# Edge blocks of 128 instead of 256 in a graph-attention and expert kernel, with the scaling of gathered rows split over two engines

### What does this kernel compute?

```python
feat_all = jnp.einsum('ni,rhid->rnhd', inputs, conv_weights)
feat_src_e = feat_all[edge_type, edge_src]
feat_dst_e = feat_all[edge_type, edge_dst]
el = jnp.sum(feat_src_e * attn_l[edge_type], axis=-1)
er = jnp.sum(feat_dst_e * attn_r[edge_type], axis=-1)
e = jax.nn.leaky_relu(el + er, negative_slope=LEAKY_SLOPE)
m = jax.ops.segment_max(e, edge_dst, num_segments=N_NODES)
ex = jnp.exp(e - m[edge_dst])
denom = jax.ops.segment_sum(ex, edge_dst, num_segments=N_NODES)
alpha = ex / denom[edge_dst]
h = jax.ops.segment_sum(alpha[..., None] * feat_src_e, edge_dst, num_segments=N_NODES)
```

### What was edited?

A block is 128 edges, so a pair is one unit; there are 967 pairs, padded to 968, and a group holds 32 pairs. Every unit is summed alone and added to the accumulator alone. The groups are one of 8 units, 29 of 32, one of 20 and one of 12; before they were one of 8, 30 of 32 and one of 28. In every full group of the loop ScalarE scales quads 5, 6 and 7, in halves between its copies; VectorE scales quad 0 at once and quads 1 to 4 tile by tile, each tile behind an addition. The additions of quads 4 and 5 move ahead of the chain of maxima and of the shifts. The table of pairs is computed in two halves in the node stage, as 1024 columns do not fit one PSUM bank.

```diff
-BLK = 2
+BLK = 1
 EBLOCKS = -(-N_EDGES // (BLK * UNIT))
 CHUNK_ROWS = (EBLOCKS + 1) * BLK
 PAIRS = EBLOCKS + TILES - 1
-GB = 16
+GB = 32
 GU = GB * BLK
-SIZES = [4] + [GB] * ((PAIRS - 18) // GB) + [14]
+SIZES = [8] + [GB] * ((PAIRS + 1 - 40) // GB) + [20, 12]
...
+        ACT_Q = (5, 6, 7)
...
         def by_act(g, j):
-            return isinstance(g, int) and (g, j) in ACT_AT
+            if isinstance(g, int) and (g == 0 or g >= LAST2):
+                return (g, j) in ACT_AT
+            return j in ACT_Q
...
-                def add(g, j, r, into):
+                def add(g, j, r, into, beside=None):
                     if j >= quads(g):
+                        if beside:
+                            scale(*beside)
                         return
                     for b in range(PQ * j, PQ * j + PQ):
                         dve.wait_ge(sum_ready, pairs_before(g) + b + 1)
                         dve.tensor_tensor(into[b % PQ], into[b % PQ], psP[:, bank(g, b, r), 0:FW], ALU.add).then_inc(sum_used, 1)
+                        if beside:
+                            scale_tile(*beside, b % PQ)
                         dve.wait_ge(sum_used, pairs_before(g) + b + 1)
+
+                def scale_tile(g, r, j, k):
+                    if j >= quads(g) or by_act(g, j):
+                        return
+                    u = j * QUAD + k
+                    feat = gath[:, r, u, 0:D].rearrange("p (h d) -> p h d", h=HEADS)
+                    alpha = psA[:, r * P + u * HEADS:r * P + (u + 1) * HEADS]
+                    ins = dve.tensor_tensor(feat, feat, alpha.unsqueeze(2).to_broadcast([P, HEADS, HD]), ALU.mult)
+                    if k == QUAD - 1:
+                        ins.then_inc(scaled, 1)
...
-                    add(a, 2, ra, sums2)
-                    scale(a, ra, 4)
+                    add(a, 2, ra, sums2, (a, ra, 4))
 
                     chunk_maxima(g, r)
                     add(a, 3, ra, sums3)
                     scale(a, ra, 5)
                     sums4, sums5 = load_tiles(a, 4)
+                    add(a, 4, ra, sums4)
 
                     chain_maxima(g)
                     if there(g + 1):
                         pick_right(g + 1, rn, 0)
-                    add(a, 4, ra, sums4)
                     scale(a, ra, 6)
                     scale(a, ra, 7)
+                    add(a, 5, ra, sums5)
                     sums6, sums7 = load_tiles(a, 6)
 
                     shifts(g, r)
-                    add(a, 5, ra, sums5)
                     add(a, 6, ra, sums6)
...
-                    add(a, 7, ra, sums7)
+                    add(a, 7, ra, sums7, (g, r, 1))
                     carry_over(g, sums0[0])
-                    scale(g, r, 1)
...
-                    add(g, 0, r, sums0)
-                    scale(g, r, 2)
+                    add(g, 0, r, sums0, (g, r, 2))
...
-                    add(g, 1, r, sums1)
-                    scale(g, r, 3)
+                    add(g, 1, r, sums1, (g, r, 3))
...
-                def scale(g, r, j):
-
-                    for u in range(j * QUAD, (j + 1) * QUAD):
+                def scale(g, r, j, halves=(0, 1)):
+
+                    half = QUAD // 2
+                    for u in range(j * QUAD + halves[0] * half, j * QUAD + (halves[-1] + 1) * half):
                         for h in range(HEADS):
                             feat = gath[:, r, u, h * HD:(h + 1) * HD]
                             ins = act.activation(feat, feat, ACT.Copy, scale=gath[:, r, u, D + h:D + h + 1])
-                    ins.then_inc(scaled_act, 1)
+                    if halves[-1] == 1:
+                        ins.then_inc(scaled_act, 1)
...
+                        if s < 2 and (not isinstance(g, int) or 0 < g - 1 < LAST2):
+                            scale(g - 1, (r - 1) % GBUFS, 7, (s,))
+                        if s >= 4 and (not isinstance(g, int) or 0 < g < LAST2):
+                            if s == 4:
+                                act.wait_ge(exp_ready, g + 1)
+                            scale(g, r, s // 2 + 3, (s % 2,))
```

More of the change, by code:

```diff
@@ L55 @@
 BASES = [sum(SIZES[:g]) for g in range(GROUPS)]
-assert sum(SIZES) == PAIRS and all(n % 2 == 0 and 0 < n <= GB for n in SIZES)
+assert sum(SIZES) == PAIRS + 1 and all(n % 4 == 0 and 0 < n <= GB for n in SIZES)
 QUAD = 4
+ROW_AT = 32
 BIG = 1.0e38
@@ L133, in pair_numbers @@
     for g in range(GROUPS):
-        n[g, :SIZES[g]] = BASES[g] + np.arange(SIZES[g])
-    return np.broadcast_to(n.reshape(1, GROUPS * GB), (TILES - 1, GROUPS * GB))
+        n[g, :SIZES[g]] = np.minimum(BASES[g] + np.arange(SIZES[g]), PAIRS)
+    return np.broadcast_to(n.reshape(1, GROUPS * GB), (ROW_AT + 1, GROUPS * GB))
 class Chain:
@@ L263, in node_stage @@
         stair = t("stair", [steps, 1])
-        numbers = t("numbers", [steps, GROUPS * GB])
+        numbers = t("numbers", [ROW_AT + 1, GROUPS * GB])
         passed = t("passed", [steps, GROUPS * GB])
-        at_pair = t("at_pair", [P, GROUPS, GB])
-        row = t("row", [1, GROUPS * GB])
+        at_pair = t("at_pair", [P, GROUPS // 2, GB])
+        row = t("row", [ROW_AT + 1, GROUPS // 2 * GB])
         meta = t("meta_n", [P, 2, 3 * UNIT], I32)
@@ L272, in node_stage @@
         psW = ctx.enter_context(nc.psum_tensor("psW", [P, 512], F32))
-        assert GROUPS * GB <= 512
+        PLACE = GROUPS // 2
+        assert 2 * PLACE == GROUPS and PLACE * GB <= 512
         cst_in, attn_in, last_in = sem("cst_in"), sem("attn_in"), sem("last_in")
@@ L290, in node_stage @@
         pairs_ready = sem("pairs_ready")
+        psW_read = sem("psW_read")
         counts_ready, counted, passed_ready, placed = sem("counts_ready"), sem("counted"), sem("passed_ready"), sem("placed")
@@ L373, in _ @@
                         if i + 5 == COLUMNS[0]:
-                            sp.wait_ge(pairs_ready, 1)
+                            sp.wait_ge(pairs_ready, 2)
                         if g >= 2 and part == 0:
@@ L432, in pass_pairs @@
                     step(dve.tensor_tensor(stair[:], psW[0:steps, 0:1], cst[0:steps, C_NUMBER:C_NUMBER + 1], ALU.add))
[L433 to L441, removed]
+                    dve.tensor_scalar(passed[:], numbers[0:steps], stair[:], None, ALU.is_gt).then_inc(passed_ready, 1)
@@ new lines, in place_pairs @@
+                def place_pairs(half):
+                    here = slice(half * PLACE * GB, (half + 1) * PLACE * GB)
+                    groups = slice(half * PLACE, (half + 1) * PLACE)
+                    dve.wait_ge(placed, half + 1)
+                    flat = sb["pair_tile"][:].rearrange("p g b -> p (g b)")[:, here]
+                    dve.tensor_copy(flat, psW[0:1, 0:PLACE * GB])
+                    dve.tensor_tensor(row[ROW_AT:], numbers[ROW_AT:, here], psW[ROW_AT:ROW_AT + 1, 0:PLACE * GB], ALU.subtract)
+                    step(dve.tensor_tensor(at_pair[:], psW[:, 0:PLACE * GB].rearrange("p (g b) -> p g b", b=GB),
+                                           cst[:, C_MASKB:C_MASKB + GB].unsqueeze(1).to_broadcast([P, PLACE, GB]), ALU.mult))
+                    dve.sem_inc(psW_read, 1)
+                    dve.tensor_scalar(sb["pair_row"][:].rearrange("p g b -> p (g b)")[:, here], row[ROW_AT:], float(BLK * HEADS), None,
@@ L442, in place_pairs @@
                                       ALU.mult).then_inc(pairs_ready, 1)
[L443 to L446, removed]
+                    step(dve.tensor_reduce(sb["tile_of"][:, groups], at_pair[:], AX.X, ALU.add))
@@ L448, in rows_of @@
+                    step(dve.tensor_scalar(sb["tile_off"][:, groups], sb["tile_of"][:, groups], -float(P), None, ALU.mult))
                 def rows_of(g):
@@ L520, in _ @@
                     if i == PLAN0 + 1:
-                        place_pairs()
+                        place_pairs(0)
+                    if i == PLAN0 + 3:
+                        place_pairs(1)
                     if i in COLUMNS:
@@ L621, in _ @@
                         pe.wait_ge(passed_ready, 1)
-                        pe.matmul(psW[:, 0:GROUPS * GB], ones[0:steps, :], passed[:], start=True, stop=True).then_inc(placed, 1)
+                        pe.matmul(psW[:, 0:PLACE * GB], ones[0:steps, :], passed[:, 0:PLACE * GB], start=True, stop=True).then_inc(placed, 1)
+                    if i == PLAN0 + 2:
+                        pe.wait_ge(psW_read, 1)
+                        pe.matmul(psW[:, 0:PLACE * GB], ones[0:steps, :], passed[:, PLACE * GB:], start=True, stop=True).then_inc(placed, 1)
 def edge_stage(nc, sb, edges, feats, xb, wr, br):
@@ L743, in edge_stage, with act_scaled @@
         ACT_SCALES = [(LAST2, j) for j in range(3, SIZES[LAST2] // PQ)] + [(LAST, j) for j in range(2, SIZES[LAST] // PQ, 2)]
-        ACT_AT = {quad: n + 1 for n, quad in enumerate(ACT_SCALES)}
+        ACT_Q = (5, 6, 7)
+        ACT_AT = {quad: n + 1 + (LAST2 - 1) * len(ACT_Q) for n, quad in enumerate(ACT_SCALES)}
         def by_act(g, j):
-            return isinstance(g, int) and (g, j) in ACT_AT
```

(21 more changed lines are left out.)

### Where does the old version spend its time?

The page is one execution under the profiler, slowest core; times in us unless marked ns, Lnnn a source line. Parts: engine busy times, 40 slices in busy tenths (PEclk is TensorE's granted clock), DMA queues, the critical chain, the costliest instruction groups (busy, mean ns, idle before and its releaser), DMA issues. The chain is left out here.

```text
span 2465.7 us, 34365 instructions
## 1 busy us (share of the span) xinstructions
PE 1904.3 (77%) x9138; PEld 1603.9 (65%) x9139; DVE 1129.6 (46%) x3075; ACT 864.2 (35%) x2347; POOL 1142.7 (46%) x1164
## 2 busy tenths in 40 slices
PE   8999143777776787778766787677787689999998
PEld 7887133556655665666655565466666578999887
DVE  5332022556555565556554665556567632211211
ACT  2222132343433333334333343343446532222221
POOL 4000744656665566666565666556640453222222
PEclk9999555777777777777677777777788689999999
DMA  6443422333333333333333333333322777887774
GB/s 238 186 170 145 110 59 70 93 87 88 90 87 86 88 93 91 92 91 88 87 91 87 88 89 88 88 86 88 90 60 77 255 256 213 254 240 248 244 234 104
DMA packets 121155, 315.49 MB, mean 128 GB/s; under 512 B 27047, under 2 KB 71335, under 8 KB 106180
## 3 DMA queue, kind: packets, MB, share of 16 engines
q0 software_dynamic: 60192, 149.24, 23.2%
q1 hardware_dynamic: 60836, 164.88, 19.4%
HBM read 257.36 MB, written 57.71 MB: 128 GB/s over the span
## 5 line engine op out<-in xcount | busy, mean ns | idle before, releaser
L787 POOL DMA_INDIRECT gath<-feats,idxT x996 | 951.3, 955 | 815.8 <-issue 274.5
L1137 PE MATMUL psP<-gath,hot 128*128 128x260 f32 x1992 | 670.2, 490 | 91.5 <-issue 52.3
L1137 PEld LDWEIGHTS psP<-gath,hot 128*128 128x128 f32 x1992 | 460.4, 243 | 195.3 <-issue 111.9
L1034 ACT COPY hotT<-psOT 128x512 f32<-128x512 f32 x249 | 144.4, 580 | 890.9 <-remote 706.5
L1096 PE MATMUL psOT<-cst,hot 128*128 128x128 f32 x996 | 205.2, 343 | 308.4 <-ACT hotT L1034 198.4
L1096 PEld LDWEIGHTS psOT<-cst,hot 128*128 128x128 f32 x996 | 152.1, 179 | 362.8 <-issue 323.8
L1121 PEld LDWEIGHTS psE<-er,hotT 128*128 128x128 f32 x1992 | 313.7, 238 | 48.2 <-issue 44.5
L1121 PE MATMUL psE<-er,hotT 128*128 x1992 | 310.9, 307 | 33.1 <-DVE er_e L818 28.1
L903 DVE TENSOR_TENSOR acc<-acc,psP 128x260 f32 x498 | 211.0, 424 | 266.0 <-remote 120.7
L1024 ACT ACTIVATE hot<-cst,ndlT 128x128 f32<-128x128 f32 x996 | 317.4, 393 | 4.7 <-PEq L325 4.7
L894 DVE TENSOR_TENSOR gath<-gath,psA 128x1024 f32<-128x1024 f32 x241 | 291.5, 1220 | 10.1 <-ACT gath L1062 2.5
(11 more groups left out here) (232 smaller groups left out, 1181.4 us busy)
## 6 DMA issues: line engine op xcount, KB each, us to landing
w1buf<-in_experts SPq DMA_DIRECT2D x43, 1030.0 KB
w2buf<-in_experts SPq DMA_DIRECT2D x43, 1024.0 KB
feats<-frow SPq DMA_DIRECT2D x29, 1040.0 KB, 3.9
gath<-feats,idxT POOLq DMA_INDIRECT x996
meta<-in_edges SPq DMA_DIRECT2D x464, 12.0 KB
acc<-slots_x SPq DMA_DIRECT2D x23, 258.0 KB
gath<-in_b SPq DMA_DIRECT2D x43, 128.0 KB
acc<-slots_x SPq DMA_DIRECT2D x20, 129.0 KB
```

The source lines that it names most:

```text
L787: pool.indirect_dma_start(gath[:, r, u], None, feats, bass.IndirectOffsetOnAxis(ap=idxT[:, r, u:u + 1], axis=0)).then_inc(gath_in[r], 16)
L1034: act.copy(hotT[:, j % 2], psOT[:]).then_inc(hotT_copied, 1)
L1137: ins = pe.matmul(psP[:, bank(g, b, r), 0:FW], hot[:, r, u], gath[:, r, u], start=u % BLK == 0, stop=u % BLK == BLK - 1)
```

### How long did it take before?

| | before |
|---|---|
| time, median of 3 runs | 2467.76 us |
| profiled execution, its own time | 2467.49 us |
| its span | 2465.7 us |
| TensorE matmul busy | 1904.3 us (77%) |
| TensorE weight load busy | 1603.9 us (65%) |
| VectorE busy | 1129.6 us (46%) |
| ScalarE busy | 864.2 us (35%) |
| GpSimd busy | 1142.7 us (46%) |
| gathers of the edge stage | 996 |
| additions to the accumulators | 498 |

### What was predicted before the run?

The prediction took the edge stage to be bound by a ring of waits rather than one full engine. It summed 2467.8 - 44 (fewer gathers) + 14 (29 groups, 0.5 us each) = 2438 us, range 2395 to 2555.

### Faster or slower?

The edit cost 6.5% of the run time.

The changed kernel takes 2630.77 us (median of 10 runs, 2614.53 to 2641.78) where the kernel before takes 2467.98 us (10 runs on the same chip): a ratio of 1.0646, 95% interval 1.0618 to 1.0675. It is slower, and above the range given. The profiled execution's span is 2621.2 us.

A forecast was written before the change was run, and what follows sets the result against it.

The forecast's parts named there:

- the longer list of record loads would not set the pace: SyncE's record loads, edge stage: 32 a group, each with half the bytes, expected to leave the group at 50.7 us.
- the less likely case of 2534 us: Edge stage: 32 record loads at the old pace take 49.6 us, group 54 us, +110 us; slower had chance 0.38.
- 28 fewer gathers, at 1.57 us each, would be worth 44 us: Edge stage, last groups: 968 gathers in place of 996, each bringing its one-hot, transposes and sum; -44 us.
- The added work of VectorE and ScalarE would cost 0.5 us a group: Edge stage, per group: VectorE +6.8, -3.7, at most +2 us, ScalarE +11.6 us, mostly idle time; +14 us in all.
- TensorE would wait sooner for VectorE: Edge stage: four PSUM banks hold four gathers instead of eight, so TensorE waits sooner; no separate size given.

### Why was the prediction wrong?

The main cause of the slowdown: a group of 32 units now has 32 pairs in place of 16, so SyncE, which loads the edge records with one DMA a pair, has 32 record loads, 8 register loads and 32 range checks to walk through for each group in place of 16, 4 and 16; that list takes 50.7 us in place of 25.8 us, and, since there is a single record buffer, it starts only when the previous records are consumed and must end before the next are. With 3.5 us from consumption to the first load and 1.3 us from the last load to the next consumption (means in the trace) it alone makes a group 55.5 us; measured were 55.79, against 50.56 before. Halving the loads alone brought the changed kernel from 2630.8 to 2474.9 us; dropping only the range checks from SyncE's list brought it within 0.3% of the kernel before; and giving the kernel before the long list alone made it 3.2% slower, at 2552.6 us.

Point by point:

- *The step that failed: the longer list of record loads would not set the pace.* The prediction expected a group of 50.7 us and 2438 us in all. It had the mechanism that came, 32 loads at the old pace, as the less likely case of 2534 us, and set it aside because "each load then carries half the bytes". But what a load takes here is SyncE's walk through the instructions around it, not the transfer: 16 loads of 12 KB took 25.8 us and 32 of 6 KB took 50.7 us, and 32 loads of 6 KB with fewer register loads took 38.8 us in the kernel before.
- *The price of that case, 2534 us, was too low by 97 us as well.* It doubled the list of one group, 24.8 us, where the mean of 27 is 25.8, and put the longer groups at 110 us (54 us each) where the trace has 146 (28 steps from 50.56 to 55.79 us), it credited 44 us for saved gathers where the end of the stage gave 1.6, and it had no term for the start, where the first records came 10.8 us later. With the long list alone, and also with the changed kernel's loads halved, that start was within 1 us of before, so it seems to take both the changed kernel's later table of pairs and the doubled loads that SyncE issues between the feature stores of the node stage; this is read from the runs and was not tried by itself.
- *28 fewer gathers, at 1.57 us each, would be worth 44 us: mis-sized.* With the loads halved, the changed kernel takes 6.9 us less than before from the last records to the end (687.6 against 694.5 us), and the 28 steps from the first records to the last 10.8 us more. Its last gather was issued 21.8 us earlier (1803.2 against 1825.0 us), but its last addition to an accumulator started 6.3 us later (1901.4 against 1895.1 us). That fits a kernel that pays by the group and not by the gather, which was not tried by itself: there are 32 groups before and after, each walks through the chain of maxima, shifts and exponentials once, and "1.57 us a gather" was the group's 50 us divided by 32.
- *The added work of VectorE and ScalarE would cost 0.5 us a group: right.* With the loads halved the group took 50.95 us against 50.56, although VectorE's busy time between 430 and 1780 us rose by 59 us and ScalarE's by 298 us. This work did fall into idle time.
- *TensorE would wait sooner for VectorE: right, and without effect on the end.* With the loads halved it waited 167 us for the additions, and its wait for ScalarE's copies fell from 162.5 to 23.9 us.

The Trainium skill, Perfetto Trace Analysis, section What "DMA-bound" means, lists a DMA sequencer bound, describes it as an issuing engine's track that is solid DMA slices, and says that large descriptors are what matters there. The trace agrees that the issuing engine was the limit, but not on the mark: a load's own slice was 0.25 us at the median and the loads came 1.6 us apart (50.6 / 32), the rest being register loads, checks and moves; and the run without the checks regained the time with the same 32 DMAs of the same size.

What stays open: the list takes 2 us longer in the changed kernel (50.7 us) than the same list in the kernel before (48.7 us), and the group 55.8 instead of 53.9 us; no run tells why. Of the 155.5 us by which the span grew, the long list alone brought 95.7; the other 59.8 are 53.8 in the 28 steps (1.92 each), 10.6 at the start and -4.6 at the end. Nor was it shown what sets the 50.6 to 51.5 us of a group once the records come in time.

### What carries over to other kernels?

Halving a tile doubles every instruction that is issued once a tile, on the queue engines too: add up the issuing engine's list for a period, at the pace the trace shows for it under load, and compare it with the period before counting what the compute engines gain. An engine that the busy table does not list can set the pace; its waits show how much room it has (532 us before, 29 after). And a price per item is only worth something if the stage really pays by the item: look whether the number of rounds changes.

### What did the runs show of the hardware?

SyncE, in the profile, does not walk at one speed. Two neighbouring stretches of the kernel after, busy time, granted clock, then share of the DMA engines' time and GB/s in the last two columns:

```profile
1047.00:1049.50 2.50, 2.50 (x16) 2.26 (x15) 2.50 (x10) 1.09 (x4) 0.95 (x1) 0.76 0.04 7
1050.40:1059.60 9.20, 4.98 (x24) 2.91 (x22) 3.87 (x12) 2.31 (x8) 5.85 (x7) 0.94 0.38 109
```

and SyncE's record loads in them, in order of time:

```profile
1047.56 1.61 SPq L184 DMA_DIRECT2D meta<-in_edges  x4
...
1053.95 0.71 SPq L184 DMA_DIRECT2D meta<-in_edges  x1
...
1056.79 0.69 SPq L184 DMA_DIRECT2D meta<-in_edges  x1
```

With little data moving, four loads go out in 1.61 us; while the gathers move 109 GB/s, they come 2.84 us apart. Undisturbed, a batch of one register load, four checked numbers and four DMAs takes 3.40 us (1044.16 to 1047.56 us), so the list of 32 would be 8 x 3.40 = 27.2 us; it takes 50.7. The factor is 1.9, as it is in the kernel before, where an estimated 4 x 3.40 = 13.6 us became 25.8 us; in the changed kernel without the checks it is 2.2: 8 x 2.38 = 19.0 us (994.16 to 996.54 us in that trace) became 41.6. Over all the load lists of the changed kernel from 430 to 1780 us, cut into stretches of 2 us, SyncE starts 12.0 of the list's instructions in a stretch with the DMA engines under a tenth busy (107 stretches) and 4.0 in one with them four to six tenths busy (196 stretches). Its pace goes less closely with GpSimd's busy time (correlation -0.47, against -0.76 for the DMA engines). That the gathers' traffic is the reason is read from these stretches, and was not tried by itself.
